# Attention and mixture-of-experts layer on 8 cores: weight conversions queued behind the bias additions, two converted pieces instead of three in the 11-tile part, and another order of the parts over the cores

### What does this kernel compute?

```python
# x: [2, 4096, 2048] f32; 16 heads of 128; 8 experts, top 2, hidden size 1024
def reference(x, Wqkv, bqkv, Wout, bout, slopes, w_gate, wi_0, wi_1, wo):
    x = x + attn(layernorm(x), Wqkv, bqkv, Wout, bout, slopes)
    return x + ffn(layernorm(x), w_gate, wi_0, wi_1, wo)

# attn: q, k, v = h @ Wqkv + bqkv; per head, causal linear attention with decay exp(-slope*distance),
#       carried through the sequence as a state S = sum of decayed k^T v; then @ Wout + bout
# ffn:  logits = h @ w_gate; the 2 best experts of each token, softmax over the two;
#       silu(h @ wi_0[e]) * (h @ wi_1[e]) @ wo[e], weighted and summed
```

### What does the change do?

Part 0 converts two pieces per expert instead of three. In the last pair no conversion is issued; after it all parts issue one with every second load of wout (before, at most 4, or 6 in part 3). In the projection loop the bias addition of tile tt+1 is issued ahead of the conversion of tile tt, in all four parts. Cores 0 to 3 of a die run the parts with 11, 5, 9 and 7 tiles (before 11, 9, 7, 5). The norm and the transposes of the first tile are issued ahead of the jump to the parts, and the gate weights have a semaphore of their own, waited for later.

```diff
-NCONVP = (3, 4, 5, 5)
+NCONVP = (2, 4, 5, 5)
...
-        CONVERTS = ((4, 4, 4, 4, 4, 4, 4, 4), (6, 6, 7, 7, 7, 7, 7, 4), (8, 8, 9, 9, 9, 9, 9, 4), (9, 10, 9, 9, 9, 9, 9, 6))[r]
+        CONVERTS = ((4, 4, 4, 4, 4, 4), (7, 8, 8, 8, 8, 8), (9, 9, 9, 9, 9, 9), (10, 10, 10, 10, 10, 10))[r]
...
                 if p == 0:
-                    if r > 0:
-                        po.wait_ge(a_ln, 8)
+                    po.wait_ge(a_ln, 8 if r > 0 else 2)
...
             load_wq(0)
+            if r == 0:
+                po.wait_ge(a_ln, 9)
             load_wkv(1)
...
             for p in range(1, NPAIR):
                 load_wq(p)
-                convert(CONVERTS[p - 1])
+                if p < NPAIR - 1:
+                    convert(CONVERTS[p - 1])
                 if p + 1 < NPAIR:
                     load_wkv(p + 1)
...
                 po.dma_start(out=s_wo2[h][:, :], in_=d_wout[h * P:(h + 1) * P, :]).then_inc(d_wo2l[h], 16)
-                if h % 2 == 1 and CONVERTS[7] > h // 2:
+                if h % 2 == 1:
                     convert(1)
...
+            BCONV = 2 if NCVP == NW else 1
             for tt in range(N):
-                add_bout(tt)
-                if r < 3:
-                    convert((2, 2, 1)[r])
+                if tt == 0:
+                    add_bout(0)
+                if tt + 1 < N:
+                    add_bout(tt + 1)
...
                 if free3 and tt == min(free3 + 1, N - 1):
                     po.wait_ge(p_op, 2 * free3)
                     load_first(3)
+                convert(BCONV)
             convert(NCONV)
...
-            first_stats(0)
-            scales(0, 0)
+            evict_t(0)
             first_stats(1)
             scales(1, 1)
-            ve.wait_ge(d_id, 16)
-            ve.wait_ge(d_const, 4 * 16)
-            ve.tensor_copy(s_wg[:], s_wgf[:]).then_inc(v_set, 1)
-            ve.tensor_scalar(s_negs[:], s_slo[:], -1.0, None, ALU.mult).then_inc(v_set, 1)
-            evict_t(0)
             first_stats(2)
             scales(2, 0)
+            ve.wait_ge(d_id, 16)
+            ve.wait_ge(d_const, 3 * 16)
+            ve.tensor_scalar(s_negs[:], s_slo[:], -1.0, None, ALU.mult).then_inc(v_set, 1)
             first_stats(3)
             scales(3, 1)
+            ve.wait_ge(d_wgl, 16)
+            ve.tensor_copy(s_wg[:], s_wgf[:]).then_inc(v_set, 1)
...
+    def first_norm_vector(ve):
+        ve.memset(s_eps[:], 1e-5).then_inc(v_set, 1)
+        ve.wait_ge(d_xl[0], 16)
+        for q in range(4):
+            ve.bn_stats(s_stat[:, 6 * q:6 * q + 6], s_xi[0][:, 512 * q:512 * (q + 1)]).then_inc(v_own, 1)
...
+    def first_transposes_tensor(te):
+        te.wait_ge(d_id, 16)
+        te.wait_ge(a_ln, 1)
...
+    numbers = [engine.partition_id() for engine in (nc.sync, nc.gpsimd, nc.scalar, nc.vector, nc.tensor)]
+    first_norm_vector(nc.vector)
+    first_norm_scalar(nc.scalar)
+    first_transposes_tensor(nc.tensor)
     for e, engine in enumerate((nc.sync, nc.gpsimd, nc.scalar, nc.vector, nc.tensor)):
-        number = engine.partition_id()
+        number = numbers[e]
...
             with engine.Else():
-                roles[1][e](engine)
+                roles[3][e](engine)
         with engine.Else():
             with engine.If(number % 4 < 3):
+                roles[1][e](engine)
+            with engine.Else():
                 roles[2][e](engine)
-            with engine.Else():
-                roles[3][e](engine)
```

More of the change, by code:

```diff
@@ L38 @@
 NTH = NTM
-NCR = 8 + 8 + NE * NTH + 64 + NBM + NBM + 1 + 4 + 1 + NW + 2 * NW
+NCR = 8 + 8 + NE * NTH + 64 + NBM + NBM + 1 + 5 + 2 + NW + 2 * NW
 def build_program():
@@ L69, in build_program @@
     d_aT = dram("aTd", [NPAIR - 2, P, 256 * OWN[3]], BF16, "Internal")
+    d_wb2 = d_wb.rearrange("r (q c) -> (r q) c", q=2)
     d_w2 = d_wffn.rearrange("r (q c) -> (r q) c", q=2)
@@ L86, in semn @@
         return [sem(name + str(i)) for i in range(n)]
+    d_wgl = sem("d_wgl")
     d_id, d_const, d_wkvl, d_wql, d_bkvl = sem("d_id"), sem("d_const"), [semn("d_wkvl" + k, 4) for k in "ab"], sem("d_wql"), semn("d_bkvl")
@@ L242, in role_program @@
         o = TAB * KiB
-        NF = NW - NCVP
+        NF = max(NW - NCVP, 1)
         s_t64 = nxt("s_t64", [P, NE * NTH], F32)
@@ L270, in role_program @@
         c_b, c_bp = rtcols(NBM)[:, 0:NB], rtcols(NBM)[:, 0:NB]
-        c_p, c_pws, c_pw2, c_w128, c_w256 = rtcols(1), rtcols(4), rtcols(1), rtcols(NW), rtcols(2 * NW)
-        c_pw = c_pws[:, NCVP - 3:NCVP - 2]
+        c_p, c_pws, c_pw2, c_w128, c_w256 = rtcols(1), rtcols(5), rtcols(2), rtcols(NW), rtcols(2 * NW)
+        c_pw = c_pws[:, NCVP - 2:NCVP - 1]
+        c_pw2 = c_pw2[:, 1:2] if NCVP == NW else c_pw2[:, 0:1]
         def xr(tt):
@@ L545, in gather_f @@
             def gather_f(b, c, q):
-                i = (b * NF + c - NCVP) * 2 + q
+                i = (b * NF + c - NW + NF) * 2 + q
+                if NCVP == NW:
+                    po.indirect_dma_start(piece(c)[:, q * 2 * C:(q + 1) * 2 * C], None, d_wb2,
+                                          bass.IndirectOffsetOnAxis(ap=s_widx2[:, i:i + 1], axis=0),
+                                          bounds_check=last_rowb2, oob_is_err=False).then_inc(d_w5[q], 16)
+                    return
                 po.indirect_dma_start(target(c)[:, q * 2 * C:(q + 1) * 2 * C], None, d_w2,
@@ L687, in evict_q @@
                 act.wait_ge(p_q, NQ * p + i + 1)
+                if p == 0 and i == 0:
+                    act.wait_ge(v_set, 3)
                 if p >= 1:
@@ L691, in evict_q @@
                                bias=s_bq[:, 2 * p + hh:2 * p + hh + 1]).then_inc(a_q, 1)
-            act.wait_ge(v_set, 1)
-            std(0, 0)
-            first_norm(0)
+            evict_t(0)
             std(1, 1)
             first_norm(1)
-            evict_t(0)
             std(2, 0)
@@ L701, in scalar_program @@
             std(3, 1)
-            act.wait_ge(v_set, 3)
+            act.wait_ge(v_set, 2)
             for t in range(ND):
@@ L793, in vector_program @@
         def vector_program(ve):
-            own = 0
+            own = 5
             def then_own(inst):
@@ L799, in then_own @@
                 inst.then_inc(v_own, 1)
-            ve.memset(s_eps[:], 1e-5).then_inc(v_set, 1)
             def stats(n, xsl, par):
@@ L1045, in vector_program @@
             ve.tensor_tensor(s_widx2[:].rearrange("p (b c) -> p b c", c=2 * NF), s_wr2[:].unsqueeze(2).broadcast_to([P, NB, 2 * NF]),
-                             c_w256[:, 2 * NCVP:2 * NW].unsqueeze(1).broadcast_to([P, NB, 2 * NF]), ALU.add).then_inc(v_widx, 1)
+                             c_w256[:, 2 * (NW - NF):2 * NW].unsqueeze(1).broadcast_to([P, NB, 2 * NF]), ALU.add).then_inc(v_widx, 1)
             def evict_x(b):
@@ L1113, in tensor_program @@
         def tensor_program(te):
-            te.wait_ge(d_id, 16)
             def transposes(n, banks, src):
@@ L1268, in rank @@
                           skip_group_check=True).then_inc(p_rk, 1)
-            first_transposes(0)
             for p in range(NPAIR):
@@ L1390, in load_first_x, with first_norm_scalar @@
         nc.sync.dma_start(out=s_xi[n][:, :], in_=d_x[n * P:(n + 1) * P, :]).then_inc(d_xl[n], 16)
+    def first_norm_vector(ve):
[3 more added lines that the diff above has]
+            ve.bn_stats(s_stat[:, 6 * q:6 * q + 6], s_xi[0][:, 512 * q:512 * (q + 1)]).then_inc(v_own, 1)
+        ve.wait_ge(v_own, 4)
+        ve.bn_aggr(s_aggr[:, 0:2], s_stat[:, 0:24]).then_inc(v_agg, 1)
+        ve.wait_ge(a_std, 1)
+        ve.reciprocal(s_rstd[:, 0:1], s_rstd[:, 0:1]).then_inc(v_own, 1)
+        ve.wait_ge(v_own, 5)
+        ve.tensor_scalar(s_nmr[:, 0:1], s_aggr[:, 0:1], s_rstd[:, 0:1], -1.0, ALU.mult, ALU.mult).then_inc(v_nmr, 1)
+    def first_norm_scalar(act):
+        act.wait_ge(v_set, 1)
+        act.wait_ge(v_agg, 1)
+        act.activation(s_rstd[:, 0:1], s_aggr[:, 1:2], AF.Sqrt, bias=s_eps[:]).then_inc(a_std, 1)
+        act.wait_ge(v_nmr, 1)
+        act.activation(s_xh0[:, :], s_xi[0][:, :], AF.Identity, bias=s_nmr[:, 0:1], scale=s_rstd[:, 0:1]).then_inc(a_ln, 1)
+    def first_transposes_tensor(te):
+        te.wait_ge(d_id, 16)
+        te.wait_ge(a_ln, 1)
+        for i in range(2):
+            for q in range(8):
+                ch = 8 * i + q
+                tp = te.transpose(pbankb(6 + i, KB)[:, q * P:(q + 1) * P], s_xh0[:, ch * P:(ch + 1) * P], c_ident)
+            tp.then_inc(p_tp, 1)
     load_first_x(0)
@@ L1395, in build_program @@
     load_first_x(2)
-    for dst, src in ((s_pts[:], d_pts), (s_bq[:], d_bq), (s_slo[:], d_slopes.partition_broadcast(P)), (s_wgf[:], d_wg)):
+    for dst, src in ((s_pts[:], d_pts), (s_bq[:], d_bq), (s_slo[:], d_slopes.partition_broadcast(P))):
         nc.sync.dma_start(out=dst, in_=src).then_inc(d_const, 16)
     nc.sync.dma_start(out=s_bkv[:, 0:512], in_=d_bkv[0:1, :].partition_broadcast(P)).then_inc(d_bkvl[0], 16)
+    nc.sync.dma_start(out=s_wgf[:], in_=d_wg).then_inc(d_wgl, 16)
     for q in range(4):
```

(12 more changed lines are left out.)

### Where does the old version spend its time?

How to read it: one execution, slowest core, us unless ns; L and a number is a source line. 1 busy time by engine, 2 the same in 40 slices (tenths; PEclk the granted TensorE clock), 3 DMA queues, 4 the chain that set the end, 5 groups by cost and what they waited for, 6 DMA issues and landing times.

```text
span 1751.5 us, 24025 instructions; the slowest of 8 cores (1666.2 to 1751.5 us)
## 1 busy us (share of the span) xinstructions
PE 1530.1 (87%) x8319; PEld 751.7 (43%) x8470; DVE 602.3 (34%) x1257; ACT 423.7 (24%) x844; POOL 376.3 (21%) x388
## 2 busy tenths in 40 slices
PE   1899999999999999999999577726987887789997
PEld 1455545445444454454544233313443333344443
DVE  3896223223232232322323134453432332323441
ACT  3886322222222122222322022210110111011111
POOL 0000010100101000010011123342544343435543
PEclk9899999999999999999999788868998998899999
DMA  8764999999999999999999999947999999997300
GB/s 205 217 227 126 172 117 118 120 122 116 129 115 118 122 119 127 110 120 120 116 154 119 186 189 189 203 110 211 272 282 254 259 270 270 251 262 177 57 1 2
DMA packets 59636, 282.59 MB, mean 161 GB/s; under 512 B 24126, under 2 KB 24638, under 8 KB 34512
## 3 DMA queue, kind: packets, MB, share of 16 engines
q0 software_dynamic: 50256, 230.41, 78.0%
q1 hardware_dynamic: 9248, 50.47, 9.3%
HBM read 584.24 MB, written 129.24 MB: 407 GB/s over the span
## 4 chain that ended last, share of the span: by engine, by line
PE 58%; DMA 31%; DVE 4%; issue 3%; ACT 1%; POOL 1%; another core or an unknown queue 0%; SPq 0%; DVEq 0%; POOLq 0%; ACTq 0%
PE pb L1145 31%; PE pb L1350 11%; DMA s_wi<-wbd,s_widx 11%; DMA wbd<-wffn_im 8%; PE pb L1368 6%; PE pb L1227 5%; DMA y<-s_xr 5%; DMA s_wo<-wout 3%; DVE s_stat L805 2%; DMA s_wgf<-wg_im 1%; DMA s_st<-wbd,s_widx 1%; PE pb L1239 1%; DMA s_wo<-wffn_im,s_widx 1%; PE pb L1121 1%; PE pb L1156 1%
## 5 line engine op out<-in xcount | busy, mean ns | idle before, releaser
L1145 PE MATMUL pb<-s_wkv,s_xT 128*128 128x512 bf16 x3360 | 767.6, 380 | 23.0 <-DVE s_xT L824 17.6
L1145 PEld LDWEIGHTS pb<-s_wkv,s_xT 128*128 128x128 bf16 x3456 | 331.7, 98 | 385.0 <-issue 23.6
L1350 PE MATMUL pb<-s_wi,s_xgT 128*128 128x512 bf16 x1321 | 306.5, 390 | 29.3 <-DMA s_wi<-wbd,s_widx 24.9
L838 DVE TENSOR_TENSOR s_kv<-pb,s_bkv 128x512 bf16<-128x512 f32 x216 | 149.0, 690 | 483.9 <-PE pb L1156 284.0
L1350 PEld LDWEIGHTS pb<-s_wi,s_xgT 128*128 128x128 bf16 x1344 | 134.0, 100 | 199.8 <-issue 53.3
L1368 PE MATMUL pb<-s_wo,s_inT 128*128 128x512 bf16 x652 | 159.7, 399 | 40.6 <-DMA s_wo<-wffn_im,s_widx 29.9
L457 POOL DMA_DIRECT2D wbd<-wffn_im x70 | 36.5, 522 | 666.6 <-DMA wbd<-wffn_im 666.3
L663 ACT ACTIVATE s_kp<-s_kv,s_rs 128x128 bf16<-128x128 bf16 x208 | 83.5, 401 | 395.4 <-DVE s_kv L838 393.5
L1079 DVE COPY s_wi<-s_st 128x2048 bf16<-128x2048 bf16 x160 | 106.4, 727 | 116.7 <-DMA s_st<-wbd,s_widx 67.6
L1368 PEld LDWEIGHTS pb<-s_wo,s_inT 128*128 128x128 bf16 x672 | 65.9, 101 | 123.3 <-issue 55.6
L1227 PE MATMUL pb<-s_xT,s_wq 128*128 128x384 bf16 (+1 forms) x512 | 103.4, 356 | 3.4 <-DVE s_xT L824 3.4
(11 more groups left out here) (134 smaller groups left out, 1129.1 us busy)
## 6 DMA issues: line engine op xcount, KB each, us to landing
wbd<-wffn_im POOLq DMA_DIRECT2D x70, 1024.0 KB, 18.8
s_xj<-xs SPq DMA_DIRECT2D x24, 1024.0 KB, 6.0
s_wkv<-wkv_im POOLq DMA_DIRECT2D x32, 512.0 KB, 23.6
s_wq<-wq_im POOLq DMA_DIRECT2D x8, 1024.0 KB, 30.2
s_wo<-wout POOLq DMA_DIRECT2D x16, 512.0 KB, 43.4
s_wi<-wffn_im POOLq DMA_DIRECT2D x8, 1024.0 KB, 45.0
s_xr<-xs SPq DMA_DIRECT2D x7, 1024.0 KB, 15.7
y<-s_xr SPq DMA_DIRECT2D x7, 1024.0 KB, 15.9
```

The costliest lines, as they stand in the source:

```text
L838: ve.tensor_tensor(kvsl(s, 0, 512), pbank(s % 2), s_bkv[:, p % 2 * 512:(p % 2 + 1) * 512], ALU.add).then_inc(v_kv, 1)
L1145: mm = te.matmul(pbank(s % 2), s_xT[:, t * C + ch * P:t * C + (ch + 1) * P], s_wkv[:, w0:w0 + 512], start=(ch == 0), stop=(ch == NCH - 1))
L1350: mm = te.matmul(pbank(i), lhs, s_wi[c][:, w0:w0 + 512], start=(ch == 0), stop=(ch == NCH - 1))
```

### How long did it take before?

| | |
|---|---|
| time, median of 3 runs | 1763.52 us (1760.72 to 1923.03) |
| profiled execution, its own time | 1755.72 us |
| its span (core 6, the 7-tile part) | 1751.5 us |
| busy: TensorE / VectorE / ScalarE / GpSimd | 87% / 34% / 24% / 21% |
| conversions on core 6 (L457) | 70 of 1 MB written each, median 18.8 us from issue to landing |
| GpSimd's idle time until an earlier conversion landed | 666.3 us, 61 times |
| GpSimd's own DMA queue | 230.41 MB, 78.0% of 16 engines' span |
| shares of the chain that ended last | TensorE 58%, DMA 31%, VectorE 4% |

### What was expected?

The prediction took the 7-tile part to set the time, its chain running through DMA from last pair to projection end. Gains 8 + 18 - 5 + 3 = 24 us take about 1762 to 1738 us, range 1712 to 1764.

### Faster or slower?

Faster: a run takes 0.77% less time than it did.

The changed kernel is 0.8% faster: the ratio of its time to that of the kernel before is 0.9923, 95% interval 0.9899 to 0.9947; the medians of all 16 runs of each are 1747.87 and 1756.09 us.

What follows compares the result with a forecast made beforehand.

Steps and rivals of the forecast that it cites:

- The 7-tile part sets the time.: Whole kernel: core 6 with 7 tiles ends 31 us after the 5-tile core and 85 us after the 11-tile one.
- Taking the conversions out of the last pair gives back 8 of the 14.3 us that TensorE waited for wout.: Last pair: wout issued once its buffers are free, but eight conversions interleave with its loads; gain 8 of 14.3 us.
- Bias additions ahead of conversions shorten the stores of y, 18 us.: Projection loop: first stores of y meet fewer conversions and near the 15.9 us median; half of 37 us taken, 18.
- Three more conversions behind wout cost 5 us.: After the last pair: three more conversions stand behind wout than before; loss 5 us.
- its strongest way to a slower kernel: Projection to experts: moved conversions keep stores long and delay the first gather of converted weights; about 20 us more, 1782 us.
- The earlier first norm gives 3 us.: Start of the kernel: earlier first norm gains perhaps 3 us, as pair 0 then waits for x loads anyway.
- The 5-tile part stays about 10 us below.: 5-tile part: had no wout stall, gains a few us, so stays about 10 us below the 7-tile part.
- The 11-tile part, which was to pay with later gathers: 11-tile part: loses conversions early, pays with f32 gathers later; its slack of 85 us holds that.

Runs made afterwards that it cites:

- queue change alone: The kernel before with only GpSimd's queue changed: no conversions in last pair, one per second wout load, next bias addition ahead of conversion; ratio 0.9959, 7-tile part 1741.9 us.

### Why the time came out inside the predicted range while several terms were wrong

The prediction was 1738 us, 1.4% below 1762; measured were 0.77% (interval 0.53% to 1.01%), or 1748 us against 1756, inside its range of 1712 to 1764. The gain is a little over half of the forecast. The main cause of so small a gain: in the part that sets the time, the one with 7 tiles, the projection became 26 us shorter in the profiled executions, and 20 of those were lost again before the experts, because the weight conversions now end 36 us later and the last scatter of routing rows stands behind them in the same DMA queue (15.5 us instead of 2.1; it landed 1.2 us after the last conversion). With three conversions put back into the last pair of heads, and nothing else changed, that scatter took 2.8 us and the way from the projection to the experts 87.8 us instead of 106.3. This part then took 18 to 19 us less than in the kernel before timed beside it, where the changed kernel gains about 10 us. The kernel as a whole did not follow (ratio 0.9918), because the part with 9 tiles now sets the time.

- *The 7-tile part sets the time.* Right before and after: it was the slowest core in 12 of the 13 runs compared of the changed kernel.
- *Taking the conversions out of the last pair gives back 8 of the 14.3 us that TensorE waited for wout.* Mis-sized on the low side: no such wait is left. With the queue change alone on the kernel before, the stretch from the keys and values to the end of the projection fell from 172 to 127 us on one of the two cores with this part and from 166 to 134 us on the other; in the whole change, on the new cores, to 146 us.
- *Bias additions ahead of conversions shorten the stores of y, 18 us.* This step failed. With the old order in the loop and all else as changed, the projection took the same 146 us, although the stores of y were 20 to 35 us long; and with the queue change alone on the kernel before, which has the new order, they still took 19 and 28 us. In the changed kernel another DMA, a 34 us load of a residual tile, stands in their place. What the new order did was to hold the first conversion of the loop back behind the second bias addition, from 986 to 1029 us; with the old order the last conversion was issued at 1103 instead of 1124 us and the scatter took 4.6 us.
- *Three more conversions behind wout cost 5 us.* The mechanism was right, the size wrong by a factor of four: the way from the projection to the experts grew by 20 us, of which 13 are the scatter and 6 the first gather. The prediction had such a loss, of about 20 us, as its strongest way to a slower kernel, at the first gather of converted weights and with stores as long as before; it came mainly at the scatter, together with the gain and not in its place. Not seen was why: the last pair left the DMA engines idle for 31 us (shares 0.87, 0.01 and 0.59 between 820 and 880 us, where before they were full), and that work had to be done later.
- *The earlier first norm gives 3 us.* No gain was seen: the keys and values end 8 us later. With the norm behind the jump again, they end at 967.6 us on one of the two cores with this part and at 971.2 us on the other; with the early norm, in the runs with the three conversions or the old loop order, at 967.5 to 972.5 us. So the norm moves nothing that these runs can tell apart, and what makes the end later than 964.5 us stays open.
- *The order of the parts* had no term. With the old order put back the kernel had the ratio 0.9930 instead of 0.9923. For the 7-tile part a projection shorter by 10 us was paid with a later scatter (24.1 us) and slower experts. The 9-tile part takes about 50 us more with the new order (1718 to 1725 us against 1665 to 1673 us), which is why it is the slowest once the 7-tile part is relieved.
- *The 5-tile part stays about 10 us below.* With the new order it is 35 to 42 us below (medians of 1703 against 1738 us on one die, 1699 against 1741 on the other); with the old order put back it was 13 us below. The 11-tile part, which was to pay with later gathers, became shorter: 1630.2 instead of 1666.2 us.

So the projection's gain, 8 + 18 = 26 us by the prediction's terms and 26 measured on this pair of profiles, matched as a sum by luck, with the wrong split; the loss behind it was four times what the prediction took. That the time fell inside the range owes to its width as much as to the terms.

Left open: why the first gather of converted weights takes 25 to 33 us after the change and 22 before. It stayed at 28.5 us with no conversion near it, and no run took it apart. Nor was it taken apart why the experts of the 7-tile part took between 514.9 and 528.5 us in the profiles.

### What carries over to other kernels?

In this kernel the DMA engines are full over most of the time ahead of the experts, and there a new order of the queue mostly moved work. In such a kernel, look first for a stretch in which the new order leaves the DMA engines idle: here it was 31 us, and part of it came back as a wait of the last thing issued, a small scatter (13 us longer). And a move of background work ahead has to be priced too: with eight conversions put into pairs that were already full the keys and values ended 42 us later, while with three put into the idle stretch they ended no later (969.7 against 972.5 us).

### What did the runs show of the hardware?

The jump to a part's program kept VectorE from its next instruction for 14.1 us when the 7-tile part stood last, behind the first norm, and for 6.9 us when it stood third. The place alone does not give this: in the changed kernel the 9-tile part, third there, had 13.1 us on core 6, and the 5-tile part, second, 6.9 us on core 5.

A small transfer waits for large ones issued ahead of it in its own queue. In four profiles the last conversion was still under way when the last scatter was issued, 9.2 to 20.1 us behind it: the scatter then took 26.0, 24.1, 15.5 and 14.5 us and landed 1.0 to 1.2 us after the conversion. In a fifth, issued 34.8 us behind it, it took 4.6 us and landed 2.5 us after. With the conversions landed long before, the same scatter took 2.1, 2.8 and 3.3 us.
